# Unit-matrix products at the heads of seven stages, and latent attention's first turn moved ahead of two batches' normalisation

**Profile.** How to read it: one execution, slowest core, us unless ns; L and a number is a source line. 1 busy time by engine, 2 the same in 40 slices (tenths; PEclk the granted TensorE clock), 3 DMA queues, 4 the chain that set the end, 5 groups by cost and what they waited for, 6 DMA issues and landing times. The chain is left out here.

```text
span 1974.7 us, 29327 instructions
## 1 busy us (share of the span) xinstructions
PE 1794.8 (91%) x10835; PEld 1243.6 (63%) x10835; DVE 1501.4 (76%) x2712; ACT 1012.3 (51%) x1504; POOL 833.4 (42%) x667
## 2 busy tenths in 40 slices
PE   4888999589999999999988999879789999989898
PEld 3666888444545454445446777667557789957686
DVE  6877986756777676767758888778699965567798
ACT  2556878356666666666645555445400130045586
POOL 3633321166767776767662344355301402002231
PEclk9998999779999999999998999899999999999899
DMA  2001111100000000000000212000000010000032
GB/s 65 2 8 62 65 65 54 51 1 1 1 1 1 1 1 1 1 1 1 1 3 17 87 64 85 12 1 1 17 11 27 32 54 1 0 12 1 13 123 97
DMA packets 21193, 51.49 MB, mean 26 GB/s; under 512 B 3563, under 2 KB 11383, under 8 KB 18116
## 3 DMA queue, kind: packets, MB, share of 16 engines
q1 hardware_dynamic: 20596, 49.53, 7.3%
q10 hardware_dynamic: 464, 0.20, 0.1%
HBM read 48.48 MB, written 1.25 MB: 25 GB/s over the span
## 5 line engine op out<-in xcount | busy, mean ns | idle before, releaser
L1589 POOL TENSOR_TENSOR sb_L_total<-sb_L_total,sb_L_probT 128x512 f32<-128x512 f32 (+1 forms) x192 | 268.2, 1421 | 61.1 <-ACT sb_L_probT L1893 56.8
L435 POOL TENSOR_TENSOR sb_L_prob<-sb_L_prob,sb_L_rsum 128x616 f32<-128x616 f32 (+1 forms) x96 | 105.7, 1123 | 245.0 <-DVE sb_L_rsum L726 245.0
L1893 ACT ACTIVATE sb_L_probT<-banks 128x1024 f32<-128x1024 f32 x128 | 131.2, 1025 | 110.7 <-PE banks L1722 110.5
L1950 DVE TENSOR_REDUCE sb_L_top_tok<-banks 128x2 f32<-128x1024 f32 x128 | 155.4, 1216 | 6.1 <-PE banks L1689 4.2
L1732 PE MATMUL banks<-sb_L_probT,sb_L_v 128*64 128x512 f32 x512 | 137.7, 617 | 0.2 <-DVE sb_L_mixedT L2001 0.2
L1586 POOL TENSOR_TENSOR sb_L_total<-sb_L_probT 128x512 f32<-128x512 f32 x64 | 80.7, 1282 | 107.9 <-ACT sb_L_probT L1893 107.9
L2314 DVE SCALAR_TENSOR_TENSOR sb_L2f_hid<-banks,sb_L2f_weight,sb_L2f_hid 128x512 f32<-128x512 f32 x176 | 122.5, 745 | 2.5 <-PE banks L97 1.6
L2384 DVE SCALAR_TENSOR_TENSOR sb_resid<-banks,sb_L2f_weight,sb_resid 128x128 f32<-128x128 f32 x192 | 67.1, 351 | 63.6 <-PE banks L97 59.0
L1294 DVE TENSOR_TENSOR sb_L0f_hid_low<-sb_L0f_raw,sb_L0f_hid_high 128x1024 fp32r<-128x1024 f32 x64 | 89.9, 1422 | 29.7 <-ACT sb_L0f_hid_high L1252 29.3
L623 ACT ACTIVATE sb_L_probT<-banks 77x512 f32<-77x512 f32 x160 | 86.6, 585 | 41.6 <-PE banks L523 41.5
L1968 DVE TENSOR_TENSOR sb_L_q_sq_low<-sb_L_q_sq,sb_L_q_sq_high 128x512 fp32r<-128x512 f32 x32 | 25.9, 808 | 102.5 <-ACT sb_L_q_sq_high L1845 102.5
(11 more groups left out here) (427 smaller groups left out, 5335.8 us busy)
## 6 DMA issues: line engine op xcount, KB each, us to landing
sb_L0f_wide<-spread_L0f SPq DMA_DIRECT2D x7, 1024.0 KB, 7.2
sb_L1f_wide<-spread_L1f SPq DMA_DIRECT2D x7, 1024.0 KB, 6.4
sb_L3f_wide<-spread_L3f SPq DMA_DIRECT2D x7, 1024.0 KB, 5.1
sb_fetched<-L2f_w SPq DMA_DIRECT2D x12, 256.0 KB, 2.6
sb_fetched<-L1f_gu SPq DMA_DIRECT2D x8, 336.0 KB, 3.1
sb_fetched<-L0f_w SPq DMA_DIRECT2D x8, 259.0 KB, 2.7
sb_fetched<-L0f_w SPq DMA_DIRECT2D x8, 256.0 KB, 3.7
sb_normT<-L2f_w SPq DMA_DIRECT2D x2, 768.0 KB, 4.8
```

Of the source, the lines that this page charges most:

```text
L435: pool.tensor_tensor(grid, grid, bcast(rsum[:, n % PROBS, half], [None, KEYS]), ALU.mult).then_inc(normed, 1)
L1589: pool.tensor_tensor(sums[rows], sums[rows], probT[rows, k, h], ALU.add).then_inc(added[h], 1)
L1893: act.activation(probT[:, k], ps[:, slot:slot + 2, :], ACT.Exp).then_inc(exped, 1)
L1950: dve.tensor_reduce(top_tok[:, :, k:k + 1].rearrange("p h k -> p (h k)"), ps[:, banks:banks + 2, :], AX.X, ALU.max).then_inc(bound_read, 1)
```

**Old kernel.**

| | before |
|---|---|
| median of 3 runs | 1976.25 us |
| the profiled execution | 1976.45 us, span 1974.7 us |
| TensorE (PE) busy | 1794.8 us, 91% |
| VectorE (DVE) busy | 1501.4 us, 76% |
| ScalarE (ACT) busy | 1012.3 us, 51% |
| GpSimd (POOL) busy | 833.4 us, 42% |
| mean granted clock of TensorE | 0.962 of full speed |

**Task.**

```python
x = x + _L0_xattn_ref(_layernorm(x), ctx_1024, ctx_1024, ...)          # 16 heads of 8
x = x + _L0_ffn_ref(_layernorm(x), ...)                                # 8 experts, top 2, relu
x = x + _L1_xattn_ref(ctx_1024, _layernorm(x), mask_BxS2_bf1, ...)     # latent attention: 16 heads of 64,
                                                                       # keys = 77 of context + 512 latents
x = x + _L1_ffn_ref(_layernorm(x), ...)                                # 8 gated experts
x = x + _L2_xattn_ref(ctx_1024, ctx_1024, _layernorm(x), mask, ...)    # 16 heads of 8, scaled mask
x = x + _L2_ffn_ref(_layernorm(x), ...)                                # 12 x 12 addressed experts, top 3
x = x + _L3_xattn_ref(_layernorm(x), ctx_1024, mask_BxS2_bk0, ...)     # 8 heads of 64
x = x + _L3_ffn_ref(_layernorm(x), ...)                                # 1 shared + 8 experts, top 2
```

**Change tried.** A helper multiplies the 128x128 unit matrix by itself n times into a PSUM bank that is free at that point; nothing reads the result, and nothing waits for it. It is called ahead of waits of TensorE at the heads of both cross attentions with heads of 8 (L0 and L2; three calls each), the three dense mixtures (L0f: 8 + 8, L1f: 20, L3f: 10), latent attention (12, and 12 ahead of the turns) and the addressed mixture (10 and 20). In latent attention TensorE's first bound now stands ahead of the transposes of batches 2 and 3 and its second ahead of two square sums' waits; on VectorE the queries of turn 0 stand ahead of the normalisation of batches 2 and 3, and the keys of turn 1 are scaled after three readings of the bound.

```diff
@@ -95,6 +95,12 @@
     pe.matmul(out, sl, mh, start=start, stop=False)
     pe.matmul(out, sh, ml, start=False, stop=False)
     return pe.matmul(out, sh, mh, start=False, stop=stop)
+
+
+def keep_busy(pe, c, bank, n):
+
+    for _ in range(n):
+        pe.matmul(c.ps[:, bank, 0:P], c.ident[:], c.ident[:], start=True, stop=True)
 
 
 class InOrder:
@@ -572,11 +578,17 @@
                 norm.wait(pe, 0)
                 for j in range(FB):
                     queries(0, j)
+                if split:
+                    keep_busy(pe, c, TURN, 10)
                 for n in range(AHEAD):
                     scores(n)
+                    if n == 0 and split:
+                        keep_busy(pe, c, TURN, 10)
                     if n == 1:
                         norm.turn(pe, 2, TURN)
                         norm.turn(pe, 3, TURN + 1)
+                        if split:
+                            keep_busy(pe, c, PV, 12)
                 norm.wait(pe)
                 for n in range(TILES):
                     tile(n)
@@ -1183,7 +1195,9 @@
                     last.then_inc(back, 1)
 
                 if folded:
+                    keep_busy(pe, c, YBANKS[0], 8)
                     shift(0)
+                keep_busy(pe, c, YBANKS[0], 8 if folded else 20 if gated else 10)
                 norm.wait_parts(pe, 0)
                 for f in range(min(F, HBANKS)):
                     hidden(0, f)
@@ -1749,21 +1763,22 @@
                 use_side(KL, 1)
                 wait_read(pe, KL, 0)
                 use_side(Q, 1)
+                wait_read(pe, NQL, 0)
+                wait_read(pe, KL, 1)
+                pe.wait_ge(padded, 1)
+                keep_busy(pe, c, 0, 12)
+                bound(0, 0)
                 norm.turn(pe, 2, 0)
                 norm.turn(pe, 3, 1)
                 wait_read(pe, Q, 0)
                 use_side(V4, 0)
                 wait_read(pe, NKC, 0)
                 use_side(NKL, 1)
+                norm.wait(pe)
+                bound(0, 1, 0)
                 wait_read(pe, NKL, 0)
                 use_side(NQL, 1)
-                wait_read(pe, NQL, 0)
-                wait_read(pe, KL, 1)
-                pe.wait_ge(padded, 1)
-                bound(0, 0)
-                norm.wait(pe)
                 pe.wait_ge(out_in, 16)
-                bound(0, 1, 0)
                 bound(0, 2)
                 pe.wait_ge(bound_read, 2)
                 bound(0, 3, 0)
@@ -2017,16 +2033,16 @@
                 scale_context(0)
                 scale_keys(0)
                 take_keys(1)
+                high_queries(0)
+                low_queries(0)
                 norm.normalise(dve, 2)
                 norm.normalise(dve, 3)
-                high_queries(0)
-                low_queries(0)
                 part_key_squares(1)
+                read_bound(0, 0)
                 part_query_squares(1)
-                scale_keys(1)
-                read_bound(0, 0)
                 read_bound(0, 1, 0)
                 read_bound(0, 2)
+                scale_keys(1)
                 read_bound(0, 3, 0)
                 read_bound(0, 4)
                 take_lead(0)
@@ -2185,6 +2201,7 @@
                 fetch.wait(pe, "small")
                 for b in range(BATCH):
                     if b == 2:
+                        keep_busy(pe, c, 0, 10)
                         norm.turn(pe, 2, 6)
                         norm.turn(pe, 3, 7)
                     norm.wait(pe, b)
@@ -2194,6 +2211,7 @@
                     last = pe.matmul(ps[:, 6 + n // 8, n % 8 * 64:n % 8 * 64 + 3 * L], addr[:, n * P:(n + 1) * P], um[:], start=True, stop=True)
                 last.then_inc(scored, 1)
                 norm.wait_parts(pe)
+                keep_busy(pe, c, 0, 20)
 
                 def first(e, u, n):
 
```

**Outcome.** About level: a run takes 0.48% less time than it did.

The change takes 1970.61 us (median of 16 runs, 1964.25 to 1974.83) against 1978.90 us before (16 runs, 1974.87 to 1985.30). The ratio is 0.9952, 95% interval 0.9943 to 0.9960: about 0.5% faster, 8 to 9.5 us. (A ratio always compares kernels timed in the same set. Ratios can differ from the quotient of the two medians by up to 0.0009. The kernel before took 1978.90 us in this set, and 1975.85 and 1975.24 in the two sets of the experiments.)

The account below looks back on a forecast made before the run. The prediction took stage middles as bound by TensorE at full clock or by VectorE, with gains only at heads. Its terms, -2.3 - 2 - 1.5 - 1.5 - 0.5 + 0.5 + 1 = -6.3 us, gave 1970 us, between 1963 and 1977.

Parts of the forecast that it names:

- TensorE at half clock is worth something only where others wait for it: All stage heads: clock falls to 0.50 while TensorE waits; a gain counts only where other engines stand still for TensorE.
- In the masked cross attention the prediction took 1.5 us off: Second masked cross attention: VectorE did nothing while TensorE made scores at half clock, at 1286 and 1300 us; about 1.5 us off.
- In the addressed mixture it took 1.5 us off: Addressed mixture: routing hangs on projections at half clock at 1422 us; 1.5 us off, if ten products hold the clock.
- The last mixture was to give 0.5 us: Last mixture: 0.5 us off.
- never lost its clock: First stage: its clock never fell, so it pays 0.5 us for products in the way.
- The price of a product: Products ahead of latent attention's turns: eight took 1.91 us at half clock, so twelve cost 2.9, about 1.4 at full.
- Latent attention's 4.3 us: Latent attention, said to gain most: 2.3 us off by filling VectorE's gap, net 2 us off by the clock.
- 2.3 us were the new order: Latent attention: first bound no longer needs batches 2 and 3 normalised, VectorE's 2.30 us gap can be filled; 2.3 us off.
- The other 2 us: Latent attention from first scores: full clock returns about 4 us, 12 products ahead of the turns cost some; net 2 off.
- The mixtures' 1 us on: The two other mixtures: products run past the wait they fill, eating what the clock returns; 1 us on.
- the sum of -6.3 us: Whole kernel: -2.3 - 2 - 1.5 - 1.5 - 0.5 + 0.5 + 1 = -6.3 us, so 1970 us.

**Why the prediction was right about the total, and which terms were not.**

The prediction was 1970 us, between 1963 and 1977; measured were 1970.61 us. The total held; several of its terms did not, and by luck their errors cancelled.

Traces were taken of the kernel before, of the whole change and of six variants of it.

**The main cause** of the gain is TensorE's granted clock in three stages: the two cross attentions with heads of 8 and the addressed mixture. With the unit-matrix products in these three alone, and no other part of the change, the kernel took 0.9963 of the time before (0.9950 to 0.9976), about 7 us of the change's 8 to 9.5; with the products in the other four alone it took 1.0020 (1.0007 to 1.0034). That it works through the clock is shown by products that stream one column in place of 128: they take TensorE as long (ten in 2.29 us against 2.40, both at full clock), the clock in the first stage then stayed at 0.50, and the kernel took 1.0044 of the time before. Between the two kinds of product lie 16 to 18 us. At half clock the products themselves take almost twice as long, and that is in this figure.

In the three stages VectorE's waits for TensorE became shorter: from 5.91 to 4.42 us for the first scores of the first stage, from 5.63 to 4.42 and from 3.44 to 2.05 in the masked cross attention, and from 5.55 to 3.40 ahead of the addressed mixture's routing. From trace to trace, before and with the whole change, the three stages became 1.5, 2.0 and 2.2 us shorter. Over the four traces with 128-column products there these steps add up to 4.7 to 5.7 us, which lies within the interval of the 7 us (5 to 10).

**That TensorE at half clock is worth something only where others wait for it** agrees with the runs: the stages that paid are those where VectorE waited 3.4 to 5.9 us for its products. At the heads of the dense mixtures its longest wait for a product was 1.67 us. Latent attention has one such wait too, 5.09 us ahead of 417.27 us in the trace before, and gained nothing that could be measured from the products; no run separates this reason from the price of the products. In the masked cross attention the prediction took 1.5 us off; the four traces with 128-column products there have 2.0 to 2.3 us, those without none. In the addressed mixture it took 1.5 us off, and the traces have 1.1 to 2.2. The last mixture was to give 0.5 us; from its head to the end of the kernel the four traces with its 10 products of 128 columns take 0.0 to 0.5 us more than the one before, and the other two without them 0.2 and 0.5: nothing.

**The first stage was read wrongly**, as one that "never lost its clock" and pays 0.5 us. It gained at least 1.5 us: behind its head, from 70 to 139 us, the four traces with 128-column products are 1.5 to 1.6 us ahead of the trace before, and the two others without products there are 1.3 to 1.4 behind it. The profile's column of the granted clock said 1.00 for its head. The durations say otherwise. With the new order of latent attention alone, which leaves the first stage as it was, the scores of the first stage run 0.26 us apart up to 30.62 us, where the clock rises:

```profile
29.85 0.46 PE L96 MATMUL banks<-sb_L_kdiag_low,sb_L_q_high 128*128 128x308 f32 x1
30.11 0.46 PE L97 MATMUL banks<-sb_L_kdiag,sb_L_q_high 128*128 128x308 f32 x1
30.36 0.46 PE L95 MATMUL banks<-sb_L_kdiag,sb_L_q_low 128*128 128x308 f32 x1
30.62 0.35 PE L96 MATMUL banks<-sb_L_kdiag_low,sb_L_q_high 128*128 128x308 f32 x1
30.81 0.30 PE L97 MATMUL banks<-sb_L_kdiag,sb_L_q_high 128*128 128x308 f32 x1
```

In the trace before, the same scores are 0.26 us apart from 27.94 to 37.36 us; with the change 0.14 us apart from the first set on (timeline of TensorE, with the change):

```profile
24.70 2.40 PE L103 MATMUL banks<-sb_ident 128*128 128x128 f32 x20
...
28.27 0.30 PE L97 MATMUL banks<-sb_L_kdiag,sb_L_q_high 128*128 128x308 f32 x1
28.41 0.30 PE L95 MATMUL banks<-sb_L_kdiag,sb_L_q_low 128*128 128x308 f32 x1
28.55 0.30 PE L96 MATMUL banks<-sb_L_kdiag_low,sb_L_q_high 128*128 128x308 f32 x1
```

The trace before has no record of the clock ahead of 40 us, and the column fills that with 1.00. The Trainium skill ("TensorE: Matmul & The Clock Gate", section "Seeing it yourself") warns that the trace's clock events can't be fully trusted. This trace bears the warning out: the fall to half clock has no record in it, so that 1.00 in the column stands beside 0.26 us from start to start, where 0.14 us is full clock.

**The price of a product was half of what it is.** The prediction took eight recorded instructions in 1.91 us for eight products, 0.24 us each at half clock. The trace counts two instructions for one product of float32 operands, so they were four products, 0.48 us each. The unit-matrix products took 0.44 us each at half clock (eight in 3.50 us) and 0.24 at full clock (ten in 2.40 us). The 12 ahead of latent attention's turns took 4.5 us where 1.4 to 2.9 were expected, and VectorE's next wait for TensorE grew from 1.80 to 2.72 us.

**Latent attention's 4.3 us is not borne out.** Of it 2.3 us were the new order. The new order alone took 0.9997 of the time before (0.9983 to 1.0010), 0.5 us, with 3 us off or 2 us on still possible; the products without it took 0.9963 and both together 0.9952, with intervals that overlap. Its first bound starts 7.6 us earlier, and the 2.30 us for which VectorE had stood idle were filled, but 2.09 us of waiting for the next piece of the bound came in their place: by the first scores the new order was 1.1 to 1.2 us ahead in the traces with it alone and with the whole change, where four traces with the old order agree within 0.02 us. That the kernel as a whole keeps this is not shown. The other 2 us, for the clock there less the price of 12 products ahead of the turns, fail as well: taking away the 12 products ahead of the turns, and the 20 of the gated mixture with them, gave 0.9963 against 0.9952 for the whole change, and against 0.9963 for all the products with the old order: no difference that these intervals show.

**The mixtures' 1 us on**, for products that run past the wait they fill in the first and the gated mixture, was too small, if anything: products in latent attention and the three dense mixtures alone cost 4 us (1 to 7). In the first dense mixture the 16 products cost 2.7 us in a trace where they ran at half clock and were through after 8.5 us, and nothing where they were through after 6.1. It stays open whether these four stages' products cost anything beside those of the other three, 0.9963 with all seven against 0.9963 with three; by adding up, 0.9983 would be expected, and the three intervals of some 0.0014 each way, taken together, are wide enough for that.

So the sum of -6.3 us came out near the measured -8.3 because 4.3 us credited to latent attention stood where some 2 us of the first stage (1.5 off in place of 0.5 on) and 0.2 to 1.2 us more in the other two belonged; what is left of the 8.3 us is not traced to a stage.

**What to carry to other kernels.**

Products that nobody reads pay at the head of a stage when TensorE waits there anyway, what it does next is at half clock, and another engine stands idle until that is done; look for the third first, as a long wait of that engine for TensorE (3.4 to 5.9 us here), since in the four other stages, three of them without such a wait at the head, the products returned nothing that could be measured. Price the filler by a row of the same shape and type, two recorded instructions for a float32 product, and keep it shorter than the wait it fills. Moving work into an engine's gap can only bring what the next wait leaves: here a gap of 2.30 us was filled and one of 2.09 opened behind it. To find which stage pays, time a kernel that has the filler there alone: one trace against another moves by 4 us in stretches that are the same.

**What the runs showed of the hardware.**

- TensorE fully busy is not TensorE at full clock: with one-column products and scores in turn it showed 2.00 us busy in each window of 2 us from 30 to 36 us, and the granted clock was 0.50, the lower of its two levels (1.2 GHz), in each.
- A float32 product of 128x128 by one column takes as long as by 128 columns, 0.23 against 0.24 us at full clock. Both load the same 128x128 weights, twice to a product (20 weight loads for ten products); that these loads set the time is a likely reading, and was not tested.
- The same kernel runs in 1964.25 to 1974.83 us (16 runs), and the place and length of the stretches at half clock differ between the traces of kernels that are alike there: the first dense mixture had its 16 products through after 6.1 us in one and 8.5 in another. The Trainium skill ("TensorE: Matmul & The Clock Gate", section "What's actually happening") says that the number of products that run at the lower clock changes from run to run with the phase at which the kernel starts; the traces agree that it changes, and what sets the phase was not tested.
